# Routing by a gathered slot table, with an expert loop interleaved with the front of the attention

## The edit

Only the two 16-bit halves of each normalized token row are stored, once, to DRAM. A table from slot to token is built on chip: one-hot matrices of each choice's row and tile, made by VectorE, are multiplied by TensorE, which gives for each slot its token and its gate. Each slot tile is gathered by an indirect DMA into SBUF and transposed from there. The expert loop no longer waits for all experts: they are split in the order in which the slot tiles use them, two before and one more ahead of the loop, five inside it. Four of the 16 q/v tiles are computed before the loop; the others, and all kv products, stand in its first six to eight tiles. In those six tiles SiLU is made from Tanh. Pairs of the attention follow every second tile, from tile 8. A token tile now holds every eighth row of a batch.

```diff
--- before.py
+++ after.py
...
-PAIR_AT = [2 + 3 * p for p in range(NP)]
-FIN_AFTER = {PAIR_AT[2 * i + 1] + 4: (2 * i, 2 * i + 2) for i in range(NP // 2)}
-ROUTE_WORDS = 3 * TT * E + 2 * TOPK * TT * E + 6 * TT + TOPK * TT + E * TT + 5 * E + E * E \
-    + 2 * ST * (E - 1) + 3 * ST + PADS * E + PADS
+GX = 8
+KT = TOPK * TT
+DUMPS = 4
+G_SCALE = 4096.0
+FIXED = 2
+FRONT = 3
+SPREAD = 6
+PAIR_AT = [8 + 2 * p for p in range(NP)]
+FIN_AFTER = {PAIR_AT[3] + 4: (0, 4), PAIR_AT[7] + 4: (4, 8)}
+KV_AT = (TB // 2 - 1, TB - 1)
+K_AFTER = {1: 1, 3: 2, 5: 3}
...
-        slots = nc.dram_tensor("slots", [ST * P, ROW], F32, kind="Internal").ap()
+        halves16 = nc.dram_tensor("halves16", [TOKENS, 2 * D], F16, kind="Internal").ap()
...
-        x_tiles = x.rearrange("(t p) d -> p t d", p=P)
-        out_pairs = out[0:TOKENS, :].rearrange("(i j p) d -> p i j d", j=2, p=P)
-        slot_tiles = slots.rearrange("(s p) c -> p s c", p=P)
-        slots16 = slots.bitcast(F16).rearrange("(s p) c -> s p c", p=P)
-        xrow16 = xrow[:, :, 0:D].bitcast(F16)
+        x_tiles = x.rearrange("(b p t) d -> p b t d", b=BATCHES, p=P)
+        half_tiles = halves16.rearrange("(b p t) c -> p b t c", b=BATCHES, p=P)
+        out_pairs = out[0:TOKENS, :].rearrange("(b p i j) d -> b i p j d", b=BATCHES, p=P, j=2)
...
-            for e in range(E - 1):
-                load_expert(e)
-            sp.wait_ge(attn_lo, 1 + KD)
-            load_expert(E - 1)
+            for e in range(E):
+                sp.dma_start(raws[:, e + 1, :], wexp[e]).then_inc(raw_loaded[e], 16)
             def transpose_k(g):
                 sp.wait_ge(kl_ready, CH * (g + 1))
+                sp.wait_ge(u_done, NP)
...
-            transpose_k(0)
-            transpose_k(1)
-            transpose_k(2)
-            for g in range(TT // CH):
-                sp.wait_ge(scattered1[g], 16 * CH)
-            sp.wait_ge(pads_scattered, 16 * PADS)
-            sp.wait_ge(scattered2, 16 * TT)
-            sp.wait_ge(w_lo, E - 2)
             def load_x(t):
+                sp.wait_ge(gathered[t % GX], 16 * (t // GX + 1))
                 wait(sp, b_done, t - 3)
-                sp.dma_start_transpose(xg[t % 4], slots16[t, :, 0:2 * D]).then_inc(xg_loaded[t % 4], 16)
-            def load_meta(t):
-                sp.dma_start(meta[:, t, :], slot_tiles[:, t, D:ROW]).then_inc(meta_loaded[t % 4], 16)
+                sp.dma_start_transpose(xg[t % 4], grow[t % GX]).then_inc(xg_loaded[t % 4], 16)
             def turn_h(t):
                 sp.wait_ge(hl_ready, t + 1)
             for t in range(3):
                 load_x(t)
-            transpose_k(3)
+            transpose_k(0)
...
-                load_meta(t)
...
+            def store_halves(b):
+                g.dma_start(half_tiles[:, b, :, :], rows16[:, TB * b:TB * (b + 1), :]).then_inc(halves_stored, 16)
             for t in range(DVE_LO):
                 pool.wait_ge(xh_ready, t + 1)
-                g.tensor_tensor(xrow16[:, t, D:2 * D], xn32[:, t, :], xrow16[:, t, 0:D],
+                g.tensor_tensor(rows16[:, t, D:2 * D], xn32[:, t, :], rows16[:, t, 0:D],
                                 ALU.subtract).then_inc(xl_ready, 1)
+                if t == TB:
+                    pool.wait_ge(xl_ready, TB)
+                    store_halves(0)
...
-            pool.wait_ge(w_scaled, 1)
-            g.tensor_tensor(w16[:, 0, 1, 0:POOL_COLS], regions[:, 2 * WCOLS:2 * WCOLS + POOL_COLS],
-                            w16[:, 0, 0, 0:POOL_COLS], ALU.subtract).then_inc(w_lo_pool, 1)
-            def scatter(index, row):
-                return g.indirect_dma_start(slots, bass.IndirectOffsetOnAxis(ap=index, axis=0), row, None)
-            pool.wait_ge(slot_ready, 1)
+            g.tensor_tensor(qv_bias16[:], qv_bias, qv_bias32, ALU.subtract).then_inc(bias_lo, 1)
             pool.wait_ge(xl_ready, DVE_LO)
             pool.wait_ge(xl_dve, TT - DVE_LO)
-            pool.wait_ge(gate_ready, 2)
-            for t in range(TT):
-                scatter(slot[:, 0, t:t + 1], xrow[:, t, :]).then_inc(scattered1[t // CH], 16)
+            store_halves(1)
+            pool.wait_ge(w_scaled, 1)
+            g.tensor_tensor(w16[:, 0, 1, :], raws[:, 1, :], w16[:, 0, 0, :], ALU.subtract).then_inc(w_lo, 1)
+            def gather(t):
+                if t >= GX:
+                    pool.wait_ge(xg_loaded[(t - GX) % 4], 16 * ((t - GX) // 4 + 1))
+                g.indirect_dma_start(grow[t % GX], None, halves16,
+                                     bass.IndirectOffsetOnAxis(ap=from_row[:, t:t + 1], axis=0)
+                                     ).then_inc(gathered[t % GX], 16)
+            pool.wait_ge(halves_stored, 16 * BATCHES)
+            pool.wait_ge(from_ready, 1)
+            for t in range(GX):
+                gather(t)
...
+            pool.wait_ge(to_ready, 1)
+            ahead = GX
             for t in range(ST):
+                reach = min(ST, t + GX + (5 if t in FIN_AFTER else 1))
+                for n in range(ahead, reach):
+                    gather(n)
+                ahead = max(ahead, reach)
...
+            def hi(j):
+                if j >= FIXED:
+                    for e in range(E):
+                        act.wait_ge(raw_loaded[e], 16)
+                    if j == FIXED:
+                        act.wait_ge(raw_of_ready, 1)
+                    at = act.value_load(raw_of[0:1, j:j + 1], min_val=1, max_val=E)
+                    raw = raws[:, bass.ds(at, 1), :].rearrange("p a c -> p (a c)")
+                else:
+                    act.wait_ge(raw_loaded[j], 16)
+                    raw = raws[:, j + 1, :]
+                wait(act, w_lo, j)
+                a.activation(w16[:, j, 0, :], raw, ACT.Copy, scale=SCALE).then_inc(w_hi, 1)
...
-            exps(0)
-            halves(0, range(2))
-            act.wait_ge(w_lo_pool, 1)
-            act.wait_ge(w_lo_0, 1)
-            hi(2)
-            halves(0, range(2, CH))
             u_out(0)
             u_out(1)
-            act.wait_ge(w_lo, 1)
-            hi(3)
-            exps(1)
-            act.wait_ge(w_lo, 2)
-            hi(4)
-            halves(1)
+            act.wait_ge(gap_ready, 1)
+            a.activation(gate2[:], gap_in[:], ACT.Exp, scale=1.0 / SCALE).then_inc(gexp_ready, 1)
             u_out(2)
             u_out(3)
-            act.wait_ge(w_lo, 3)
-            hi(5)
-            exps(2)
-            halves(2)
-            kv_halves(0)
-            act.wait_ge(w_lo, 4)
-            hi(6)
+            exps(0)
+            exps(1)
+            hi(1)
             u_out(4)
             u_out(5)
+            exps(2)
             exps(3)
-            act.wait_ge(w_lo, 5)
-            hi(7)
-            halves(3)
             u_out(6)
             u_out(7)
-            a.activation(warm[:], log_scale[:], ACT.Silu).then_inc(warm_done, 1)
-            kv_halves(1)
+            halves(0)
+            halves(1)
+            hi(2)
+            halves(2)
+            halves(3)
...
-            act.wait_ge(w_lo, E - 1)
+            act.wait_ge(to_ready, 1)
             for t in range(ST + 2):
+                if t < SPREAD:
+                    exps(2 * t + CH)
+                if t == SPREAD:
+                    a.activation(warm[:], log_scale[:], ACT.Silu).then_inc(warm_done, 1)
                 if phase(t, 2) is not None:
                     y_norm(phase(t, 2))
                 if t < ST:
                     silu(t)
+                if t < SPREAD:
+                    exps(2 * t + CH + 1)
                 if phase(t, 1) is not None:
                     u_gates(phase(t, 1))
                 if phase(t, 2) is not None:
                     z_hi(phase(t, 2))
                 if t < ST:
                     h_hi(t)
+                if t < SPREAD:
+                    halves(2 * t + CH)
+                    halves(2 * t + CH + 1)
+                if FRONT + t < E:
+                    hi(FRONT + t)
+                if t in KV_AT:
+                    kv_halves(KV_AT.index(t))
...
+            def lo(j):
+                dve.wait_ge(w_hi, j + 1)
+                if j >= FIXED:
+                    at = dve.value_load(raw_of[0:1, j:j + 1], min_val=1, max_val=E)
+                    raw = raws[:, bass.ds(at, 1), :].rearrange("p a c -> p (a c)")
+                else:
+                    raw = raws[:, j + 1, :]
+                dve.wait_ge(w_lo, j)
+                v.scalar_tensor_tensor(w16[:, j, 1, :], raw, SCALE, w16[:, j, 0, :], ALU.mult, ALU.subtract
+                                       ).then_inc(w_lo, 1)
...
+            chain(v.tensor_copy(slot, slotf.rearrange("p k t -> p (k t)")))
+            chain(v.tensor_scalar(slot_row, slot, P - 1, None, ALU.bitwise_and))
+            chain(v.tensor_scalar(slot_tile, slot, 7, None, ALU.arith_shift_right))
+            chain(v.tensor_copy(row_at, slot_row))
+            chain(v.tensor_copy(tile_at, slot_tile))
+            dve.wait_ge(halves_stored, 16 * BATCHES)
```

(185 more changed lines are left out.)

343 lines of the change are left out of this document (139 added, 204 removed).

## The program it belongs to

```python
# x: (2, 1024, 256); D = 256, 16 heads of 16; E = 8 experts, I = 512, top 2
xn = layernorm(x)
# attention, no softmax: q = k
q = elu(xn @ Wqk + bqk); v = silu(xn @ Wv + bv); u = silu(xn @ Wu + bu)
kv = einsum('bhnd,bhne->bhde', q, v)
o = layernorm(einsum('bhnd,bhde->bhne', q, kv)) * ln_g + ln_b
attn = (u * o) @ Wo + bo
# experts: top 2 of 8 by softmax of xn @ gate_w.T, weights renormalized
h = silu(xn @ w1[e].T) * (xn @ w3[e].T)
ffn = sum over the two chosen e of weight_e * (h @ w2[e].T)
out = x + attn + ffn
```

## Baseline

| what | value |
|---|---|
| timed runs, median | 312.75 us |
| span of the profiled execution | 310.1 us |
| the timed runs, one by one | 311.27, 312.75, 316.74 us |
| PE busy | 239.5 us (77%) |
| DVE busy | 181.7 us (59%) |
| ACT busy | 156.4 us (50%) |
| POOL busy | 149.1 us (48%) |
| first expert matmul | 114.43 us |
| last `hidden` of the loop begins | 287.01 us |

### Profiler output for the unedited kernel

One profiled execution on the slowest core, in us unless ns is written; L12 is line 12 of the kernel. 1 busy time (PEld: TensorE's weight loads), 2 busy tenths in 40 slices (PEclk: granted clock), 3 DMA queues, 4 the chain that ended last, 5 costly groups with the idle time before them and its releaser, 6 DMA issues.

```text
span 310.1 us, 5880 instructions
## 1 busy us (share of the span) xinstructions
PE 239.5 (77%) x1656; PEld 148.0 (48%) x1656; DVE 181.7 (59%) x433; ACT 156.4 (50%) x288; POOL 149.1 (48%) x128
## 2 busy tenths in 40 slices
PE   0328999497950029999999999999999999899730
PEld 0118457155640004566766656657665455455420
DVE  3898999939990004867768585867674333323200
ACT  2876956994890003546364645454464344343300
POOL 6374458888987710062432244425450465045561
PEclk9999799879995559999999999999999999999955
DMA  6999941569842235595887978799999899969763
GB/s 200 412 423 427 426 199 61 145 136 306 236 105 104 102 84 112 99 145 80 141 100 112 149 117 130 120 136 128 114 133 125 137 121 145 158 119 142 103 68 34
DMA packets 90001, 49.11 MB, mean 158 GB/s; under 512 B 78098, under 2 KB 87314, under 8 KB 88788
## 3 DMA queue, kind: packets, MB, share of 16 engines
q1 hardware_dynamic: 80020, 33.36, 49.7%
q0 software_dynamic: 9952, 15.38, 28.9%
HBM read 18.01 MB, written 15.38 MB: 108 GB/s over the span
## 4 chain that ended last, share of the span: by engine, by line
PE 50%; POOL 18%; DMA 12%; DVE 9%; issue 7%; POOLq 2%; SPq 0%; ACT 0%; DVEq 0%
PE bank L1114 31%; POOL slots L411 17%; PE bank L1127 13%; DMA regions<-slots 8%; PE bank L1165 3%; DMA area<-x 3%; DVE kT L689 2%; PE bank L1142 2%; POOLq L432 1%; PE bank L1154 1%; DVE area L812 1%; DMA slots<-xrow,slot 1%; DVE wa L695 1%; DVE stats L677 1%; DVE xT L704 1%
## 5 line engine op out<-in xcount | busy, mean ns | idle before, releaser
L1114 PE MATMUL bank<-regions 128*128 x468 | 108.8, 383 | 26.6 <-DMA regions<-slots 24.5
L441 POOL DMA_INDIRECT out<-xrow x39 | 62.3, 1597 | 111.4 <-issue 59.1
L1114 PEld LDWEIGHTS bank<-regions 128*128 128x128 f16 x468 | 44.3, 99 | 77.7 <-issue 31.9
L917 DVE SCALAR_TENSOR_TENSOR regions<-bank,regions 128x512 f32<-128x512 f32 x39 | 27.0, 692 | 63.9 <-PE bank L1114 63.4
L1127 PE MATMUL bank<-regions 128*128 x468 | 58.7, 276 | 4.1 <-DMA regions<-regions 4.1
L1127 PEld LDWEIGHTS bank<-regions 128*128 128x128 f16 x468 | 45.8, 99 | 17.4 <-issue 5.8
L596 ACT ACTIVATE regions<-regions 128x512 f16<-128x512 f32 x39 | 24.6, 630 | 56.8 <-DVE regions L917 54.9
L591 ACT ACTIVATE regions<-bank 128x512 f32<-128x512 f32 x39 | 23.3, 597 | 51.4 <-PE bank L1114 51.1
L411 POOL DMA_INDIRECT slots<-xrow,slot x32 | 42.3, 1322 | 12.8 <-issue 9.4
L922 DVE TENSOR_TENSOR regions<-regions 128x512 f16<-128x512 f32 x39 | 26.9, 690 | 22.0 <-ACT regions L596 22.0
L1035 PE MATMUL bank<-wa,xT 128*128 128x512 f16 x96 | 26.3, 415 | 0.0
(11 more groups left out here) (142 smaller groups left out, 292.6 us busy)
## 6 DMA issues: line engine op xcount, KB each, us to landing
regions<-wexp SPq DMA_DIRECT2D x8, 1536.0 KB, 20.9
out<-xT POOLq DMA_DIRECT2D x8, 256.0 KB, 6.9
area<-x SPq DMA_DIRECT2D x2, 768.0 KB, 8.0
regions<-wattn SPq DMA_DIRECT2D x1, 1032.0 KB, 11.1
out<-padrow POOLq DMA_DIRECT2D x1, 896.0 KB
regions<-slots SPq DMA_TRANSPOSE x39, 3.7
regions<-regions SPq DMA_TRANSPOSE x39
xrow<-slots SPq DMA_DIRECT2D x39, 1.0 KB, 2.5
```

The lines of the kernel that those rows point to most:

```text
L441: g.indirect_dma_start(out, bass.IndirectOffsetOnAxis(ap=meta[:, t, 0:1].bitcast(I32), axis=0), ysb[t % RING], None, compute_op=ALU.add).t ...
L917: v.scalar_tensor_tensor(h32[t % 2], ps_b[t % 2][:], 1.0 / SCALE, s32[t % 2], ALU.mult, ALU.mult).then_inc(h_ready, 1)
L1114: last = mm(bank_[:], xg[t % 4][:, KD * d + k, :], w16[:, bass.ds(e, 1), w, at:at + I].rearrange("p a c -> p (a c)"), start=(k == 0 and n ...
```

## Measured

Change in run time: +10.2%.

The changed kernel took 339.6 us (median of 4 runs, 339.38 to 341.88). Beside it the kernel before took 312.01 us. The medians are 27.6 us apart, 8.8%; the ratio on record, which compares fast runs with fast runs, is 1.102, 95% interval 1.094 to 1.110. The changed kernel is 9 to 10% slower, outside the range given. The profiled execution's span is 337.6 us, 27.5 us over the span before.

A forecast was written before the change was run, and what follows sets the result against it. Bounds: the wait for scatters and splits before the loop, then TensorE. 310.1 - 38 + 28 + 3 = 303 us of span, about 2 us more by timed runs: 305 us predicted, 8 times in 10 between 294 and 317 us.

The forecast's parts named there:

- third step: First six tiles of the expert loop: ScalarE about 8 us, VectorE over 7 against TensorE's 8; 3 us added, including key transposes.
- The opening: Start of the expert loop: without the scatters, after a longer VectorE chain, it opens at about 76 us, 38 us earlier.
- The moved work: Inside the TensorE-bound loop: twelve of sixteen q/v products (18 us) and all kv products (10.1 us) give 28 us back.
- the gap: Before the loop: TensorE busy 1.4 of 25 us from 90 to 115 us, waiting for scatters, their landing and expert splits.
- Pairs in every second tile: Attention pairs in the expert loop: every second tile, they fit beneath TensorE; no time was added for them.

## Looking back

### Why the prediction was wrong

The prediction had three steps: the loop opens 38 us sooner; 28 us of TensorE work moves into it; and ScalarE, VectorE and transposes add only 3 us, since ScalarE has 8 and VectorE over 7 us of work in a tile's step against TensorE's 8. The main cause of the slowdown is in the third step. It compared sums of busy time per engine, which holds only if the two engines work at the same time. In the order of the change they took turns: the first six steps of the loop took 72.1 us, and with the same operations in another order 54.8 us.

The span is 34.5 us over the forecast of 303 us: 1.6 us by the opening, 19.8 us from there to the seventh expert tile (50.8 us more than in the kernel before, where 28 + 3 were forecast), 15.0 us in the 32 steps after it, which the sum put at nothing, less 1.9 us in the tail.

- **The opening: right.** Forecast about 76 us, measured 78.0 us. The long one-hot comparison took 4.43 us (forecast 4.5). The first expert tile's SiLU part started 32.6 us sooner than in the kernel before.
- **The moved work: 4 to 7 us too small.** The 28 us priced a q/v matmul at 0.216 us, after the experts' wide ones; the q/v matmuls themselves had taken 0.27 us each in the kernel before (26.3 us for 96). In the front of the loop the moved matmuls kept TensorE busy for 35.2 us, and for 32.3 us with the queues reordered, when the granted clock was 1.00 instead of 0.86.
- **The front steps: the step that failed.** The sums were not too low: in the first six steps ScalarE was busy 38.4 us (6.4 a tile), VectorE 41.8 us (7.0 a tile). But an expert's weights are split in two operations, a conversion to the high half on ScalarE (2.76 us) and then the low half on VectorE (3.36 us). These two, the next tile's maps (VectorE's part of q and v) and product of h, ScalarE's halves of h and k, and the next conversion form a ring of up to 11.4 us a tile, and a kv block queued behind such a split kept TensorE waiting 12.8 us more. Reordering the two queues, with no operation removed and the same busy times, took the six steps from 72.1 to 54.8 us and the time from 339.6 to 324.7 us. From the opening to the seventh tile it was then 33.0 us more than in the kernel before, close to the 31 forecast. Cutting the splits inside the loop to 64 columns gave 50.8 us and 320.0 us. Leaving the front in the same order but ahead of all expert tiles gave low halves 9.3 to 9.8 us apart with no expert tile among them, and 355.0 us. So the expert tiles did not set that pace. Data came late only once the ring was open: with the queues reordered a transpose of keys held ScalarE for 4.3 us in the fifth step.
- **What the gap had hidden.** I counted the scatters as time to be won. But in the kernel before, while GpSimd scattered, VectorE was busy 9.77 and 9.99 of 10 us (70 to 90 us) with splits and maps, whose low halves came 4.6 to 6.4 us apart but for one gap of 10.4 us. What the scatters left open was one wait of TensorE of 23.6 us. In the changed kernel from 60 to 70 us VectorE was busy 4.95 and ScalarE 4.14 of 10 us, while the table's dependents waited in line. Reordering that stretch alone opened the loop nearly 8 us sooner and gave 331.7 us.
- **Pairs in every second tile: 0.7 us each too cheap.** Two tiles with a pair took 10.9 us; three tiles with one took 14.1 us before. At 3.9 us a tile without one, a pair costs 3.1 us against 2.4 us. Eight times 0.7 us and the stall below (6.9 us over 3.9) are most of the 15.0 us that the last 32 steps lost. With pairs in every third tile the loop ended 11.7 us sooner, but the time fell only from 339.6 to 337.4 us.
- **The output additions: left out of the sum.** GpSimd adds expert rows in order, and around a bunch of attention additions it must wait for all before and all of the bunch. Bunches of four 256 KB transfers came with one step of 10.8 us late in the loop; in a quicker order of the queues, where the same step took 13.2 us, leaving the attention's additions out brought it to 4.1 us and the time down by 5.4 us. The Trainium skill, "DMA: Bandwidth & Descriptors", section "Rules for kernel authors", says that an accumulating transfer reads its destination and writes it later, so that another write in between is lost, and that the earlier transfer's semaphore has to be waited for. By that rule these waits can't be dropped; no run here tried it.

The two reorderings together (loop and opening, with the register load ahead of its wait) took the changed kernel from 339.6 to 313.0 us with the pairs as they were, ratio 1.008 (1.002 to 1.014) to the kernel before. With pairs in every third tile it took 310.1 us beside 311.2 us for the kernel before, ratio 0.997 (0.992 to 1.002). So the slot table and the interleaving are no loss in themselves: with the same operations in another order the slowdown is gone. They are no gain either as far as shown. That last loop ended 12 us before that of the kernel before, but its tail was 30.0 us instead of 21.6 us. In its trace the chain that ended last runs through GpSimd's additions, with 8.89 us for the landing of the last bunch. How much a better bunch would give stays open: making that bunch smaller by making the first one larger gave 315.2 us, with a step of 15.9 us in the loop while the bunch of six was under way.

### What to carry to other kernels

When work of several engines is put into one loop, don't compare busy sums; follow one round through the queues in program order, and ask what each operation stands behind. A long operation that waits for another engine belongs behind the work that the other engine waits for, so that producer and consumer lie beside each other. And before counting a gap as won, look at what the other engines did in it: work that was hidden there has to be hidden again elsewhere.

### What the runs showed of the hardware

- A register load by VectorE (the expert's place) took its sequencer 0.30 to 1.04 us, and from the end of ScalarE's conversion to the low half it was 0.77 to 1.51 us. With the load moved ahead of the wait it was 0.13 to 0.15 us, and the time went from 339.6 to 332.8 us; with the low half already placed later, the first six steps were only 0.9 us shorter.
- Comparing 4,096 16-bit elements with broadcast inputs took VectorE 4.43 us, 1.08 ns per element, close to the 1.09 ns (3.35 and 3.36 us for 3,072) of the low half, whose expert weights are 32-bit and whose other operands are 16-bit: 16-bit operands throughout made it no quicker here.
- Other transfers were slow beside a bunch of accumulating DMAs. After a bunch of four, one transposing DMA's issue took 5.0 us instead of 1.23 us, and the transposed tile asked for just before it landed only after 11.0 us (median of its kind 3.9 us). In another order of the queues, leaving the additions out brought the late step from 13.2 to 4.1 us.
- A drain costs much even for few transfers. From the start of a bunch of 256 KB additions to the next expert addition it was 8.6 to 11.4 us for two transfers, 12.6 to 15.4 us for four and 21.7 us for six.
